# One pass of statistics for two normalisations in a row, and a later place for the sixth normalisation and the context steps

### Which function is being tuned?

```python
def _layernorm(x, axis=-1, eps=1e-05):
    m = jnp.mean(x, axis=axis, keepdims=True)
    v = jnp.var(x, axis=axis, keepdims=True)
    return (x - m) / jnp.sqrt(v + eps)

def _L1_xattn_ref(x, latents, Wq, Wkv, Wo, ln1_w, ln1_b, ln2_w, ln2_b):   # called with (ctx_1024, x, ...)
    xn = _layernorm(x, ln1_w, ln1_b)
    ln = _layernorm(latents, ln2_w, ln2_b)
    q = ln @ Wq
    kv = jnp.concatenate([xn, ln], axis=-2) @ Wkv
    ...
    w = jax.nn.softmax(logits, axis=-1)
    return out @ Wo

x = _layernorm(x + _L0_attn_ref(x, ...))            # norm 1, 16 heads of 64
x = _layernorm(x + _L0_xattn_ref(x, ctx, ctx, ...)) # norm 2, 16 heads of 8
x = _layernorm(x + _L0_ffn_ref(x, ...))             # norm 3, top 2 of 8 experts, gelu
x = _layernorm(x + _L1_attn_ref(x, ...))            # norm 4, only the diagonal of the softmax is used
x = _layernorm(x + _L1_xattn_ref(ctx, x, ...))      # norm 5 inside it, norm 6 after it
x = _layernorm(x + _L1_ffn_ref(x, ...))             # top 1 of 8 experts and a shared one
```

### What does the change do?

Four things change. The fourth and the fifth normalisation share one pass of statistics: with variance v of the input, the twice-normalised rows are (x - mean) / sqrt(v (1 + eps) + eps^2), which is applied first (`veps5`, `rstd5`, to x0), and the once-normalised rows x1, which only the residual sum of stage E reads, are applied later. The sixth normalisation of batch b-1 moves on VectorE from the head of batch b to a place between the third and the fourth maximum of stage A's first pair. The keys and values of the small heads move behind the second maximum, and the normalisation of the context behind the fourth. GpSimd's order at the head of a batch becomes: roots of norm 6 of the batch before, root of the context, clearing `v_m`, its copies, the sums of the pairs.

```diff
--- before.py
+++ after.py
@@ -103,6 +103,7 @@
         xh, xl = keyh[:, 0:T], keyl[:, 0:T]
         stats, mv, veps, rstd = sb("stats", [P, TT, 6]), sb("mv", [P, TT, 2]), sb("veps", [P, TT]), sb("rstd", [P, TT])
         mv6, veps6, rstd6 = sb("mv6", [P, TT, 2]), sb("veps6", [P, TT]), sb("rstd6", [P, TT])
+        veps5, rstd5 = sb("veps5", [P, TT]), sb("rstd5", [P, TT])
         negm, sums, rec, diag = (sb(n, [P, TILES]) for n in ("negm", "sums", "rec", "diag"))
         minus_max, ctx_max = sb("minus_max", [P, TT, 2, DH]), sb("ctx_max", [P, 2, TT])
         over_sum = sb("over_sum", [P, T])
@@ -420,12 +421,12 @@
         @block.gpsimd
         def _(pool):
 
-            def inverse_roots(b, k):
+            def inverse_roots(b, k, eps_var=veps, root=rstd):
 
                 for half in range(2 if k else 1):
                     rows, t = (P, slice(2 * half, 2 * half + 2)) if k else (CTX, slice(0, 1))
                     pool.wait_ge(var_ok, past(var_ok) + half_normed(k, half))
-                    nc.gpsimd.tensor_tensor(rstd[0:rows, t], veps[0:rows, t], neg_half[0:rows, t], ALU.pow).then_inc(rstd_ok, 1)
+                    nc.gpsimd.tensor_tensor(root[0:rows, t], eps_var[0:rows, t], neg_half[0:rows, t], ALU.pow).then_inc(rstd_ok, 1)
 
 
             def expert_inverse_roots():
@@ -451,9 +452,12 @@
 
             for b in range(BATCH):
                 batch[0] = b
-                inverse_roots(b, 0)
                 if b:
                     pool.wait_ge(att["E"]["resid"], past(att["E"]["resid"]))
+                    batch[0] = b - 1
+                    inverse_roots(b - 1, 6)
+                    batch[0] = b
+                inverse_roots(b, 0)
                 nc.gpsimd.memset(v_m, 0.0).then_inc(B_["vzero"], 1)
                 pool.wait_ge(B_["vzero"], past(B_["vzero"]) + 1)
                 pool.wait_ge(B_["v"], past(B_["v"]) + 1)
@@ -507,11 +511,11 @@
                         nc.gpsimd.tensor_tensor(*weights_spread(u), ALU.mult).then_inc(D_["r"], 1)
                 if b:
                     expert_inverse_roots()
-                inverse_roots(b, 4)
+                inverse_roots(b, 4, veps5, rstd5)
                 inverse_roots(b, 5)
                 for p in range(PAIRS):
                     add_probs(att["E"], TT + 1, p)
-                inverse_roots(b, 6)
+            inverse_roots(b, 6)
             batch[0] = BATCH
             expert_inverse_roots()
 
@@ -984,7 +988,7 @@
                 stay_warm(16, 5)
                 pe.wait_ge(xn_ok, past(xn_ok) + normed(0))
                 pe.transpose(OB[:, 0:CTX], cz[0:CTX, :], ident[0:CTX, 0:CTX]).then_inc(xt_mm, 1)
-                transpose_x(b, 5, x0, 11, 5)
+                transpose_x(b, 4, x0, 11, 5)
                 begin_attention(att["E"], TT + 1)
                 attention(b, "E", TT + 1, next_values)
             batch[0] = BATCH
@@ -1190,23 +1194,36 @@
                     for t in range(h.start, h.stop):
                         ins = v.bn_aggr(mean_var[0:rows, t, :], stats[0:rows, t, :])
                     link(ins)
-                    v.tensor_scalar(eps_var[0:rows, h], mean_var[0:rows, h, 1], EPS, None, ALU.add).then_inc(ready, 1)
+                    if ready is not None:
+                        v.tensor_scalar(eps_var[0:rows, h], mean_var[0:rows, h, 1], EPS, None, ALU.add).then_inc(ready, 1)
 
             HALVES = [slice(0, 2), slice(2, 4)]
 
+            def apply_norm(k, src, dst, rows=P, n=TT, root=rstd):
+
+                for i, h in enumerate(HALVES if n == TT else [slice(0, n)]):
+                    dve.wait_ge(rstd_ok, past(rstd_ok) + half_normed(k, i))
+                    if k == 6 and i == 0 and batch[0]:
+                        dve.wait_ge(stored, past(stored))
+                    for t in range(h.start, h.stop):
+                        v.tensor_scalar(dst[0:rows, t, :], src[0:rows, t, :], mv[0:rows, t, 0:1], root[0:rows, t:t + 1],
+                                        ALU.subtract, ALU.mult).then_inc(xn_ok, 1)
+
             def norm(b, k, src, dst, rows=P, n=TT, beside=None):
 
-                halves = HALVES if n == TT else [slice(0, n)]
-                norm_stats(src, mv, veps, var_ok, rows, halves)
+                norm_stats(src, mv, veps, var_ok, rows, HALVES if n == TT else [slice(0, n)])
                 if beside is not None:
                     beside()
-                for i, h in enumerate(halves):
-                    dve.wait_ge(rstd_ok, past(rstd_ok) + half_normed(k, i))
-                    if k == 6 and i == 0 and b:
-                        dve.wait_ge(stored, past(stored))
-                    for t in range(h.start, h.stop):
-                        v.tensor_scalar(dst[0:rows, t, :], src[0:rows, t, :], mv[0:rows, t, 0:1], rstd[0:rows, t:t + 1],
-                                        ALU.subtract, ALU.mult).then_inc(xn_ok, 1)
+                apply_norm(k, src, dst, rows, n)
+
+            def norm_of_norm(src, once, twice):
+
+                norm_stats(src, mv, veps, None, P, HALVES)
+                for h in HALVES:
+                    v.tensor_scalar(veps5[:, h], mv[:, h, 1], 1.0 + EPS, EPS * EPS, ALU.mult, ALU.add).then_inc(var_ok, 1)
+                for h in HALVES:
+                    v.tensor_scalar(veps[:, h], mv[:, h, 1], EPS, None, ALU.add).then_inc(var_ok, 1)
+                apply_norm(4, src, twice, root=rstd5)
 
             def experts_stats():
                 dve.wait_ge(F_["acc"], past(F_["acc"]) + EXP + 1)
@@ -1315,11 +1332,6 @@
                         split_next_x()
                     if p >= 1 and nk == TT:
                         reciprocal(p - 1, 0)
-                    elif nk == TT:
-                        small_heads_kv(b)
-                        if b:
-                            dve.wait_ge(loaded, past(loaded))
-                        norm(b, 0, c_in[:].rearrange("p (o d) -> p o d", o=1), cz[:].rearrange("p (o d) -> p o d", o=1), CTX, 1)
                     if ahead:
                         max_tile(p + 1, 1)
                         if nk > TT:
@@ -1328,12 +1340,20 @@
                         head_max(h, 1)
                     if p >= 1:
                         reciprocal(p - 1, 0 if nk > TT else 1)
+                    elif nk == TT:
+                        small_heads_kv(b)
                     if ahead:
                         max_tile(p + 1, 2)
                     elif begin_next:
                         head_max(h, 2)
                     if p >= 1 and nk > TT:
                         reciprocal(p - 1, 1)
+                    elif p == 0 and nk == TT and b:
+                        dve.wait_ge(loaded, past(loaded))
+                        dve.wait_ge(att["E"]["resid"], past(att["E"]["resid"]))
+                        batch[0] = b - 1
+                        norm(b - 1, 6, res, x6)
+                        batch[0] = b
                     if ahead:
                         max_tile(p + 1, 3)
                         if nk > TT:
@@ -1342,6 +1362,8 @@
                         head_max(h, 3)
                     if p >= 1:
                         normalise(p - 1)
+                    elif nk == TT:
+                        norm(b, 0, c_in[:].rearrange("p (o d) -> p o d", o=1), cz[:].rearrange("p (o d) -> p o d", o=1), CTX, 1)
                     if more:
                         k_lo(p + 2)
                         q_lo(p + 2)
@@ -1568,9 +1590,7 @@
                 diagonal_attention(b, b > 0)
                 dve.wait_ge(D_["resid"], past(D_["resid"]) + 1)
                 link(v.tensor_tensor(res[:], tiles(ps[:, 1, :]), tiles(xd), ALU.add))
-                norm(b, 4, res, x1)
-                dve.wait_ge(xn_ok, past(xn_ok) + normed(4))
-                norm(b, 5, x1, x0)
+                norm_of_norm(res, x1, x0)
                 dve.wait_ge(xt_mm, past(xt_mm) + 4)
                 v.tensor_scalar(key32[:, T:KEYS], OB[:, 0:CTX], lnE[:, 0:1], lnE[:, 1:2], ALU.mult, ALU.add)
                 dve.wait_ge(xt_mm, past(xt_mm) + 5)
@@ -1578,12 +1598,13 @@
                 x_lo(b, 4, key32[:], KPAD)
                 if b:
                     experts_norm()
+                apply_norm(5, res, x1)
                 begin_attention(att["E"])
                 attention(b, "E", TT + 1)
                 ins = v.tensor_tensor(res[:], tiles(ps[:, 5, :]), x1[:], ALU.add)
                 ins.then_inc(att["E"]["resid"], 1)
-                dve.wait_ge(att["E"]["resid"], past(att["E"]["resid"]) + 1)
-                norm(b, 6, res, x6)
+            dve.wait_ge(att["E"]["resid"], past(att["E"]["resid"]) + 1)
+            norm(b, 6, res, x6)
             batch[0] = BATCH
             swiglu_experts()
             experts_stats()
```

### What does the profiler show before the change?

The page is one execution under the profiler, slowest core; times in us unless marked ns, Lnnn a source line. Parts: engine busy times, 40 slices in busy tenths (PEclk is TensorE's granted clock), DMA queues, the critical chain, the costliest instruction groups (busy, mean ns, idle before and its releaser), DMA issues.

```text
span 1901.8 us, 24131 instructions
## 1 busy us (share of the span) xinstructions
PE 1647.9 (87%) x9156; PEld 979.3 (51%) x9156; DVE 1374.2 (72%) x2243; ACT 808.6 (43%) x1363; POOL 832.9 (44%) x526
## 2 busy tenths in 40 slices
PE   3998768999997877899999878799999886879988
PEld 1446626445446544644545644555554563464555
DVE  4796566786896669688597658778779565977854
ACT  3452363454442256254353326444444243724421
POOL 0554343564554225266465214346645441426640
PEclk9999957999999989899999979999999997999999
DMA  8000210001000210001000210000100011000000
GB/s 342 1 1 1 93 51 14 1 16 63 1 1 23 70 41 12 19 1 67 12 1 1 78 36 31 19 1 1 67 12 1 1 78 44 23 6 1 1 1 6
DMA packets 31938, 58.92 MB, mean 31 GB/s; under 512 B 19868, under 2 KB 25552, under 8 KB 29264
## 3 DMA queue, kind: packets, MB, share of 16 engines
q1 hardware_dynamic: 31824, 57.38, 8.5%
HBM read 45.84 MB, written 11.53 MB: 30 GB/s over the span
## 4 chain that ended last, share of the span: by engine, by line
PE 67%; DVE 16%; DMA 4%; ACT 4%; issue 3%; POOL 1%; SPq 1%; DVEq 0%; ACTq 0%; POOLq 0%
PE ps L527 64%; DMA arena_r<-k_scratch 3%; DVE negm L1509 3%; PE ps L641 1%; PE ps L830 1%; ACT arena L1143 1%; DMA k_scratch<-arena 1%; DVE arena L1458 1%; POOL rstd L428 1%; DVE arena L1382 1%; DVE x L1414 1%; DVE over_sum L1299 1%; DVE stats L1184 1%; DVE minus_max L1291 1%; DVE arena L1448 1%
## 5 line engine op out<-in xcount | busy, mean ns | idle before, releaser
L450 POOL TENSOR_TENSOR arena<-arena 128x1024 f32<-128x1024 f32 x224 | 543.6, 2427 | 412.9 <-ACT arena L1055 395.2
L527 PE MATMUL ps<-arena_r 64*128 64x512 f32 (+3 forms) x2744 | 550.4, 434 | 64.3 <-DMA arena_r<-k_scratch 47.5
L1055 ACT ACTIVATE arena<-ps 128x1024 f32<-128x1024 f32 (+1 forms) x288 | 294.9, 1024 | 373.6 <-PE ps L527 373.6
L527 PEld LDWEIGHTS ps<-arena_r 64*128 64x128 f32 (+2 forms) x2744 | 261.8, 189 | 357.2 <-issue 160.1
L1291 DVE TENSOR_REDUCE minus_max<-ps 128x2 f32<-128x1024 f32 x224 | 269.4, 1203 | 114.1 <-PE ps L527 114.0
L527 PE MATMUL ps<-arena 128*64 128x512 f32 (+1 forms) x1152 | 300.0, 618 | 0.0
L1299 DVE RECIPROCAL over_sum<-ps 128x256 f32<-128x256 f32 x128 | 221.7, 1740 | 89.5 <-PE ps L527 89.5
L1143 ACT ACTIVATE arena<-ps,negm 128x512 f32<-128x512 f32 x256 | 174.3, 690 | 117.1 <-DVE negm L1509 116.2
L1509 DVE TENSOR_REDUCE negm<-ps 128x1 f32<-128x512 f32 x256 | 165.6, 679 | 68.5 <-PE ps L527 68.5
L497 POOL TENSOR_TENSOR arena<-arena,ident 128x512 f32<-128x512 f32 x64 | 81.4, 1271 | 240.9 <-ACT arena L1143 202.5
L428 POOL TENSOR_TENSOR rstd<-veps,neg_half 128x2 f32<-128x2 f32 (+1 forms) x52 | 35.3, 694 | 237.5 <-DVE veps L1193 237.5
(11 more groups left out here) (221 smaller groups left out, 2294.8 us busy)
## 6 DMA issues: line engine op xcount, KB each, us to landing
att_w<-w_scratch SPq DMA_DIRECT2D x7, 3072.0 KB, 10.5
arena_r<-q_scratch SPq DMA_DIRECT2D x16, 256.0 KB
arena_r<-k_scratch SPq DMA_DIRECT2D x32, 128.0 KB
w_scratch<-arena_r SPq DMA_DIRECT2D x1, 3072.0 KB, 11.3
w_scratch<-att_w SPq DMA_DIRECT2D x1, 3072.0 KB, 20.2
att_wo<-woA_dram SPq DMA_DIRECT2D x4, 512.0 KB, 3.4
att_wo<-woE_dram SPq DMA_DIRECT2D x4, 512.0 KB, 11.9
q_scratch<-arena SPq DMA_DIRECT2D x8, 192.0 KB, 2.8
```

Of the source, the lines that this page charges most:

```text
L450: nc.gpsimd.tensor_tensor(acc[p % 2][0:r], first[0:r], pt[(nk * p + k) % SLOTS][0:r], ALU.add).then_inc(s["padd"], 1)
L527: return pe.matmul(out, lhsT, rhs, start=start, stop=stop, skip_group_check=True)
L1055: nc.scalar.activation(pt[i % SLOTS][0:n].rearrange("p (hh t) -> p hh t", hh=2), ps[0:n, 0:2, :], ACT.Exp).then_inc(s["prob"], 1)
```

### How fast was the old version?

| | |
|---|---|
| time, median of 3 runs | 1901.62 us (1896.16 to 1903.7) |
| time of the profiled execution | 1903.07 us, span 1901.8 us |
| mean granted TensorE clock | 0.939 |
| TensorE matmuls busy | 1647.9 us (87%) |
| VectorE busy | 1374.2 us (72%) |
| ScalarE busy | 808.6 us (43%) |
| GpSimd busy | 832.9 us (44%) |
| chain that ended last, by engine | TensorE 67%, VectorE 16%, DMA 4%, ScalarE 4%, issue 3%, GpSimd 1% |
| GpSimd's sums of probabilities | 224 of 2427 ns on average |

### What was predicted before the run?

It took TensorE, helped by GpSimd's sums, to set the pace in first-stage attention pairs and a chain of normalisations between layers. 1901.6 - 3.6 + 13.9 + 8 = 1920 us; it predicted 1919 us, range 1905 to 1931.

### What happened to the run time?

New time over old: 1.0082, so slower.

| | before | after |
|---|---|---|
| time, median | 1902.03 us (1896.16 to 1907.42, 7 runs) | 1916.76 us (1910.24 to 1922.72, 7 runs) |
| ratio to before | | 1.0082, 95% interval 1.0063 to 1.01 |
| profiled execution, span | 1901.8 us | 1919.5 us |
| mean granted clock | 0.939 | 0.939 |
| GpSimd's share of the chain that ended last | 1% | 3% |

The change made the kernel slower by 14.7 us, 0.8%. The profiled executions differ by 17.7 us.

What follows compares the result with a forecast made beforehand.

Steps and rivals of the forecast that it cites:

- The gain of the shared statistics: Where norm 4 meets stage E: x0 tiles ready 3.1 us earlier, but filler limits the gain to 0.9 us a batch.
- The first pair's maxima sooner: Head of a batch, stage A: norm 6 leaves it, so the first pair's maxima come about 3 us sooner.
- GpSimd's sums late: First pair: sums start behind late roots, delaying TensorE's total by 5.2 us in batch 0, 2.9 three times; 13.9 in all.
- Half speed behind the wait: TensorE-bound pair after some 6 us idle: half speed for 3 to 6 us, 2 us a batch, 8 in all.
- The other side: Pair 1 regains the wait, boundary keeps 3 us, fifth norm 3.1: about 1885 us; chance of over 0.5% faster 0.07.
- term of the normalisations: Norms 4 and 5, ahead of stage E's transposes: 0.9 us a batch saved, 3.6 us in all.
- term of the moves: First pair and the pair behind it: 13.9 us lost to late sums plus 8 us to half speed.

### Why was the prediction right?

The forecast was 1919 us, slower; it is 1916.8 us. The change has two halves that pull apart. Norms 4 and 5 share their statistics: alone, that made the kernel 7.3 us faster (1894.9 against 1902.2 us). Norm 6 and the context steps go behind maxima of the next batch's first pair, and with them GpSimd's order changes: alone, that made it 23.9 us slower (1926.1 us). The main cause of the loss is GpSimd's in-order queue. At the head of a batch it has to wait for the statistics of norm 6 and then for those of the context, which VectorE now makes only after the fourth maximum, and only then starts to sum the first pair's probabilities; TensorE's total of that pair, and what TensorE has behind it in the second pair, waits for the last sum, 22.9 us in four waits of 5.6 to 5.8 us. When GpSimd summed the first pair ahead of the context's root and of clearing `v_m`, with all else of the change kept but the place where the context norm is applied, the kernel took 1898.0 us: 18.8 us less than the whole change.

**The gain of the shared statistics, put at 0.9 us a batch.** The x0 tiles are ready early, but 11 filler matmuls, whose output isn't used, stand in front of the transposes. Measured from norm 4's residual sum to the scaled keys: 7.8 us before, 6.8 after, 1.0 us a batch. With 2 filler matmuls instead of 11 this stretch fell to 4.75 us, so the filler was the bound. This step held in the trace. In the medians the shared statistics are worth 7.3 us, not 3.6. The profiled executions of the two kernels, at the same mean granted clock of 0.939, differ by 4.0 us; the ten runs with shared statistics averaged 0.942, and at the rate that the 25 runs before show (1.0 us for 0.001 of clock) this goes with the other 3 us, an estimate.

**The first pair's maxima sooner by about 3 us.** They are: the transposes of the second pair's maxima stand 11.8 us behind norm 6's residual sum, against 14.9 before in batch 2. This gain never reaches the end, because the total that follows waits for GpSimd. The four waits first eat it up, and so their 22.9 us delay the totals by 13.8 us only.

**GpSimd's sums late.** The prediction built the chain from rows of the kernel before: in batch 0, sums from about 63.2 to 70.6 us; measured 63.35 to 70.66, the total at 70.71 against 65.42, 5.3 us lost (5.2 predicted). At the boundary into batch 2 it had the sums start 14.4 us behind the residual sum and end 21.6 behind it; measured 14.1 and 21.4, the total 21.5 against 18.7 before, 2.8 us lost (2.9 predicted). The sums stand at the same place within 0.02 us at the two other boundaries, where 2.9 and 2.8 us were lost: 13.8 us in all, 13.9 predicted.

**Half speed behind the wait, put at 2 us a batch.** Before, the granted clock was 0.50 in the first pair of batch 2, behind an idle stretch that is 2.3 us between weight loads, as the prediction has it, and 1.8 us between matmuls; after, the first pair runs at 1.00, and the clock is 0.50 and 0.57 in the 6 us behind TensorE's idle stretch, in a pair that TensorE bounds. From the total to the transposes of the third pair's maxima, the loss grew by another 1.6 us in batch 0 and by 1.5, 2.6 and 1.6 us at the boundaries, 7.4 us against 8 predicted. The Trainium skill, in "TensorE: Matmul & The Clock Gate", Part 1, says that the array drops to 1.2 GHz after an idle stretch and comes back with sustained matmuls; the trace agrees, with 0.50 behind 5.75 us of idle time and 1.00 from 969 us on.

**The other side: the second pair regains the wait.** It doesn't. In batch 2 the transposes of the third pair's maxima follow those of the second 12.4 us later before, and 20.9 us later after. The pair behind it takes 12.4 to 12.5 us, before and after alike: TensorE has no slack there to make up for anything. The 1885 us put on this case doesn't follow from its two terms either: 3 us at three boundaries and 3.1 us in four batches, off 1901.6, give 1880 us.

**What the sum left out.** Up to the third pair the four batches lost 21.1 us in the trace (6.9, 4.4, 5.4 and 4.4), and the normalisation gave 4.2 back. The rest of the stages is not neutral, as the sum took it: stage E was 8.9 us longer and stages B to D 7.6 shorter. Both go with the granted clock. From the scaled keys to the end of stage E its mean was 0.97 in every batch before, and 0.95, 0.95, 0.96 and 0.96 after. With the moves alone it was 0.97 in all four and the stretch was not longer (within 0.3 us); with the shared statistics alone it was 0.96 in three batches, and these were 1.4 to 1.6 us longer, 4.3 us over the four (batch 0 was 0.2 us shorter). So about half of the 8.9 us comes with the shared statistics alone, and the other half only where both halves of the change are in. In stages B to D the mean was 0.77, 0.93, 0.92 and 0.91 before, and 0.79, 0.94, 0.95 and 0.92 after. The two terms nearly cancel in the profiled execution, which is luck rather than foresight: the forecast's middle is within 2.2 us of the median with a term of the normalisations that was 3.7 us too small and a term of the moves (21.9) that was 2 us below the 23.9 measured alone, two errors of opposite sign.

### What carries over to other kernels?

When work of one engine is moved past a wait, look at what the helper engine's in-order queue has behind that work: here a root of 0.55 us that waited for late statistics held back 7.3 us of sums, and TensorE stood still for 5.6 to 5.8 us of them each time. Moving a dependency chain off the head of a stage gains nothing where the next join waits for another engine; follow each engine up to that join before counting the gain. When a chain gets shorter, the filler matmuls that covered it can be the next bound: here 2 of them instead of 11 brought the scaled keys forward by 2.0 us.

### What did the runs show of the hardware?

A VectorE operation can be held for the whole length of a GpSimd operation. With GpSimd's sums put first, the third tile of norm 6 (a subtract and multiply, 128x128 float32, SBUF to SBUF) started 0.08 us after a GpSimd sum and ended 0.08 us after it, 2.34 us instead of 0.35, at all three batch boundaries; the fourth tile, which started behind that sum and ahead of the next, took 0.34. The Trainium skill, in "SBUF — State Buffer", under "SBUF: two separate sides", describes the port pair that the two engines share as an exclusive lock, held for the whole instruction; the trace agrees, 2.34 us for both.

The same idle time of TensorE does not always cost the clock. Before, 1.8 us between matmuls in the first pair of batch 2 were followed by granted clocks of 0.50 and 0.52 in two windows of 3 us. With the change, 1.8 us of idle time in front of the second pair's transposes left the clock at 1.00 in the windows around it, and it fell to 0.50 only with the 5.75 us of idle time that came next.

The granted clock also moves with the timing of a stage whose instructions are nearly the same. In stage E the shared statistics changed only the start and the place of one VectorE step, and the low level lasted longer in three of four batches and cost 1.4 to 1.6 us each. With the moves alone, which leave stages B to D as they were, these were 2.9 us shorter over the four batches. Why the clock falls for longer or shorter there was not tested.

Most of the scatter between runs goes with the clock as well: the 25 runs of the kernel before reach from 1895.6 us at a mean granted clock of 0.945 to 1911.3 us at 0.932.
